# A third mask buffer, and another schedule of mask building, in a graph attention kernel

### Which function is being tuned?

```python
def gat_layer(x, adj, W, a_self, a_neigh, b):          # 8 heads, 64 features each
    feat = jnp.einsum('nf,hfo->hno', x, W)
    e = attn_self[:, :, None] + attn_neigh[:, None, :]
    e = jax.nn.leaky_relu(e, 0.2)
    e = e + -1e10 * (1.0 - adj)[None, :, :]             # the mask
    alpha = jax.nn.softmax(e, axis=-1)
    out = jnp.einsum('hnm,hmo->hno', alpha, feat) + b[:, None, :]
    ...
    return jax.nn.elu(out)
def per_graph(x, a):
    return gat_layer(gat_layer(x, a, W0, ...), a, W1, ...)
x = x + jax.vmap(per_graph)(ctx_512, _layernorm(x))     # graph attention
x = x + ffn_on_selected_rows(_layernorm(x))             # L0 ffn
x = x + cross_attention(_layernorm(x), ctx_512)         # L1 attention
x = x + gated_ffn(_layernorm(x))                        # L1 ffn
```

### What was edited?

A third mask buffer is added, and the buffer of a graph is its number modulo three. The mask of graph 2 then has a buffer that nobody uses before, and graph 3 takes the one of graph 0. The 17 operations of graph 2 move from steps 97 to 125 to steps 52 to 93; those of graph 3 from steps 129 to 157 to steps 98 to 154. No operation is added or removed.

```diff
-        mask = sb("g_mask", [P, 2, NT, N])
+        MASKS = 3
+        mask = sb("g_mask", [P, MASKS, NT, N])
@@
         def mask_at(graph, n):
-            return 12 + n if graph == 1 else 97 + 32 * (graph - 2) + n * 30 // MASK_STEPS
+            return (None, 12 + n, 52 + n * 44 // MASK_STEPS, 98 + n * 60 // MASK_STEPS)[graph]
@@
             def mask_of(graph):
                 first = graph * MASK_STEPS
-                own = mask[:, graph % 2, :, :]
+                own = mask[:, graph % MASKS, :, :]
@@
                     dve.tensor_tensor_reduce(expo[:, i % NE, :], relu_ps[i % 2][:, :],
-                                             mask[:, SEGMENTS[segment][1] % 2, i % NT, :],
+                                             mask[:, SEGMENTS[segment][1] % MASKS, i % NT, :],
                                              -1.0, BIG, ALU.add, ALU.min, neg_max[:, i % 8:i % 8 + 1]
                                              ).then_inc(expo_ready, 1)
```

### Where does the old version spend its time?

One profiled execution on the slowest core, in us unless ns is written; L12 is line 12 of the kernel. 1 busy time (PEld: TensorE's weight loads), 2 busy tenths in 40 slices (PEclk: granted clock), 3 DMA queues, 4 the chain that ended last, 5 costly groups with the idle time before them and its releaser, 6 DMA issues. The chain is left out here.

```text
span 1951.2 us, 25282 instructions
## 1 busy us (share of the span) xinstructions
PE 1828.9 (94%) x8708; PEld 1336.2 (68%) x8708; DVE 1313.8 (67%) x2725; ACT 989.7 (51%) x2084; POOL 855.0 (44%) x577
## 2 busy tenths in 40 slices
PE   5899879997698899899999999999899999999999
PEld 2444434543474688688878887888678888888887
DVE  7988999988614777678877877787543344444434
ACT  5888888886630565456555655555322121212121
POOL 0456566755010555455665576557322232322222
PEclk8999999998799999999999999999999999999999
DMA  5313121312832555555545555555201000010102
GB/s 175 127 51 97 53 78 52 102 53 82 308 115 80 174 173 173 139 144 167 157 135 179 147 147 143 182 153 179 91 16 30 20 18 32 17 33 17 33 1 87
DMA packets 84269, 202.95 MB, mean 104 GB/s; under 512 B 9648, under 2 KB 35504, under 8 KB 77360
## 3 DMA queue, kind: packets, MB, share of 16 engines
q1 hardware_dynamic: 82224, 194.19, 33.0%
q10 hardware_dynamic: 1920, 7.14, 1.0%
HBM read 119.77 MB, written 31.20 MB: 77 GB/s over the span
## 5 line engine op out<-in xcount | busy, mean ns | idle before, releaser
L1463 POOL TENSOR_SCALAR x_expo<-x_expo,x_rsums 128x512 f32<-128x512 f32 x256 | 401.7, 1575 | 350.5 <-DVE x_rsums L1738 349.1
L1634 ACT ACTIVATE x_expo<-x_score_ps,x_neg_max 128x512 f32<-128x512 f32 x256 | 176.7, 690 | 209.2 <-DVE x_neg_max L1733 209.1
L1997 POOL TENSOR_TENSOR f_z_low<-f_z,f_z_high 128x512 fp32r<-128x512 f32 x64 | 83.1, 1298 | 415.0 <-ACT f_z_high L2122 415.0
L2197 DVE SCALAR_TENSOR_TENSOR f_z<-f_up_ps,f_scale_now,f_silu 128x512 f32<-128x512 f32 x64 | 48.1, 752 | 304.5 <-PE f_up_ps L2046 304.4
L378 PEld LDWEIGHTS g_turn_ps<-ident,g_expo 128*128 128x128 f32 x1024 | 114.9, 144 | 159.9 <-DVE g_probs_t L585 122.6
L1812 DVE TENSOR_TENSOR x_probs_low<-x_turn_ps,x_probs_high 128x512 fp32r<-128x512 f32 x256 | 176.2, 689 | 54.9 <-ACT x_probs_high L1669 54.2
L476 ACT ACTIVATE g_expo<-g_expo,g_neg_max 128x512 f32<-128x512 f32 x256 | 183.4, 717 | 46.8 <-DVE g_neg_max L644 46.4
L378 PE MATMUL g_turn_ps<-ident,g_expo 128*128 128x128 f32 x1024 | 164.7, 288 | 34.6 <-DVE g_probs_t L585 31.0
L1570 PE MATMUL x_out_ps<-x_o_now,x_latent_high 128*128 128x512 f32 x512 | 192.5, 417 | 4.2 <-DVE x_res L1826 2.3
L1733 DVE TENSOR_REDUCE x_neg_max<-x_score_ps 128x1 f32<-128x512 f32 x256 | 169.7, 685 | 33.5 <-PE x_score_ps L1480 32.0
L585 DVE COPY g_probs_t<-g_turn_ps 128x512 f32<-128x512 f32 x256 | 175.0, 684 | 23.0 <-PE g_turn_ps L378 21.5
(11 more groups left out here) (274 smaller groups left out, 4175.1 us busy)
## 6 DMA issues: line engine op xcount, KB each, us to landing
x_k_stack<-x_made SPq DMA_DIRECT2D x128, 256.0 KB, 4.9
x_o_now<-o_split SPq DMA_DIRECT2D x24, 1024.0 KB, 5.1
g_neigh<-score_rows SPq DMA_DIRECT2D x64, 256.0 KB, 3.2
x_q_stack<-x_made SPq DMA_DIRECT2D x128, 128.0 KB, 2.3
x_w_now<-w_split SPq DMA_DIRECT2D x24, 640.0 KB, 4.2
o_split<-x_o_now SPq DMA_DIRECT2D x8, 1024.0 KB, 6.9
f_raw<-in_up_gate SPq DMA_DIRECT2D x16, 512.0 KB, 3.8
w_split<-x_w_now SPq DMA_DIRECT2D x8, 640.0 KB, 5.6
```

The costliest lines, as they stand in the source:

```text
L1463: pool.tensor_scalar(expo[:, n % NE, :], expo[:, n % NE, :], rsums[:, n % 8:n % 8 + 1], None, ALU.mult).then_inc(probs_ready, 1)
L1634: act.activation(expo[:, n % NE, :], score_ps[n % 2][:, :], ACT.Exp, bias=neg_max[:, n % 8:n % 8 + 1], accum_out=sums[:, n % 8:n % 8 + 1]) ...
```

### How long did it take before?

| what | value |
|---|---|
| median of 3 runs | 1958.43 us |
| the profiled execution's own time | 1953.03 us |
| its span in the trace | 1951.2 us |
| TensorE busy | 1828.9 us (94%) |
| VectorE busy | 1313.8 us (67%) |
| ScalarE busy | 989.7 us (51%) |
| GpSimd busy | 855.0 us (44%) |
| first and last L644 (mask add) start | 20.5 and 464.3 us |

### Did it help?

New time over old: 0.9921, so faster.

The changed kernel took 1943.55 us, the median of 6 runs (1940.0 to 1949.35), against 1958.72 us for the kernel before in 6 runs (1956.43 to 1960.32). The ratio is 0.9921, with a 95% interval of 0.9906 to 0.9937: 15.2 us less, where 6 were forecast. The profiled execution took 1940.0 us.

What follows compares the result with a forecast made beforehand. VectorE was taken to bound the kernel where both masks are built, steps 96 to 160. One mask moved out saves 7.2 us, late turns cost 1.5, so 5.7 us less: 1952.7 us, range 1947.5 to 1958.

Steps and rivals of the forecast that it cites:

- VectorE bounds steps 96 to 160, TensorE the steps ahead, and filling those gives 1.5 us back: Steps 96 to 160: VectorE busy 113.76 of 114 us; ahead of them TensorE bounds, and late turns cost 1.5 us.
- A mask costs 7.2 us there, and TensorE stays below VectorE: Steps 96 to 160: taking one mask out saves 7.2 us; TensorE's 94 us stay below VectorE's about 106.
- Spreading the other mask is worth nothing by itself: Steps 96 to 160: spreading graph 3's mask wider gains nothing, as VectorE is full on both sides of step 128.
- Odd long mask operations are an uncertainty of a few us either way: Mask operations of 3.52 and 2.38 us: new places mean new collisions, a few us either way, nothing in the sum.
- The feared outcome: Stretch ahead of step 96: three more long GpSimd operations met, about 3 us each, 9 us lost, about 1962 us.

### Why was the prediction too small?

The change made the kernel 15.2 us faster (1958.72 to 1943.55 us, ratio 0.9921), and 5.7 were forecast, with 1947.5 to 1958 us as the range. The direction and the place were right; the size was not, mainly because one term, the hold-ups by GpSimd, was put at nothing.

**The main cause.** In steps 96 to 160 of the graph attention VectorE sets the pace, and these steps went from 117.00 to 104.14 us in the traces. Of the 12.86 us, 7.71 are there as well when GpSimd's butterfly operations are left out of both kernels (109.97 and 102.26 us): that is mask work taken out or fitted into idle time. The other 5.15 are collisions, VectorE's mask operations held up by GpSimd's. The butterflies lengthened these steps by 7.03 us in the kernel before (117.00 against 109.97) and by 1.88 in the changed one (104.14 against 102.26).

**The forecast: VectorE bounds steps 96 to 160, TensorE the steps ahead, and filling those gives 1.5 us back.** Right. After the change VectorE was still busy 113.56 of 114 us in the one stretch, and in the other it took on 6 us of work for 0.97 us of time.

**The forecast: A mask costs 7.2 us there, and TensorE stays below VectorE.** The cost was right as work, not as time. With the butterflies left out, moving graph 2's mask alone took 5.76 us from steps 96 to 128 (55.45 to 49.69), because without any mask VectorE sat idle for 1.72 us of them. The forecast compared TensorE's 94 us with VectorE's 106 over both halves of the stretch; in the half that lost its mask, TensorE was the fuller engine (48.80 of 50 us busy, against 48.28).

**The forecast: Spreading the other mask is worth nothing by itself, because VectorE is full on both sides of step 128.** Wrong. VectorE was full ahead of step 128 only because graph 2's mask was there. With that gone, about half of graph 3's mask went there and filled most of the idle time: spreading it brought 1.96 us without butterflies (104.22 to 102.26) in the traces, of which some 1.3 are idle time filled and the rest was not traced. With butterflies it brought 5.2 us (109.35 to 104.14), as it also left the places of two of the four long collisions, the 3.52 us one among them. It was luck that the two misses nearly cancel: 5.76 + 1.96 is 7.7 us, close to the forecast 7.2.

**The forecast: Odd long mask operations are an uncertainty of a few us either way.** This is the step that failed and cost the prediction its size: collisions stood in the sum with nothing, and were worth 5.15 us in favour of the change. The trace showed operations of 3.52 and 2.38 us against 0.54 and 0.43, and they were read as noise that the new places would have as well. They are not noise: the same four operations were as long, within 0.01 us, in the kernel with only the third buffer added. They also depend on the place: with graph 3's mask begun three steps later, its first two operations no longer took 1.61 and 3.52 us; the first took 1.99 and the kernel 4.4 us less (1.2 to 7.4). The 8.1 us over the medians in steps 96 to 160 were a fixed part of the time before, and the old places were poor ones for graph 3's mask: two operations stood beside the last butterfly stage and the 4.57 us multiply. The feared outcome, more collisions in the stretch that TensorE bounds, came in small, some 1.7 us over the medians, and cost nothing that shows: steps 48 to 96 of the changed kernel took 85.80 us with the butterflies and without.

**What stays open.** The medians differ by 15.2 us, the two profiled executions by 13.0, and the fastest of all executions of each kernel by 12.6 (1952.61 and 1940.0). The changed stages explain 11.9 us (12.86 less 0.97), the other 1.1 of the two traces are small differences ahead of the first step and behind the last, and some 2 us by which the medians differ more have no cause here. The third buffer alone brought nothing (ratio 1.0015, 0.9997 to 1.0034). Within one kernel, time goes with TensorE's granted clock: of 40 executions of the kernel before, those with a mean clock of 0.981 took about 1955 us and those with 0.975 about 1962.5. One trace with a longer time, that of the third buffer alone, showed the clock lost around 620 to 640 us, long after the changed steps (0.71, against 0.91 before), and 2.84 us more in steps 0 to 48, ahead of them. The changed kernel's 6 runs had mean clocks of 0.979 to 0.985. Whether ending the graph attention earlier makes that loss rarer, or whether 6 runs were lucky, was not tested.

### What carries over to other kernels?

When an operation of the engine that sets the pace takes several times its median, look at what GpSimd runs at its end: here a `tensor_scalar` from SBUF to SBUF ended 0.28 us after a GpSimd tensor-tensor operation, every time that it began during one, and in a static schedule this is a fixed cost. Moving the operation by a few steps can lower it, or only change which operation it meets. So add to the cost of work that is moved what its operations really took in the old place, and check the new place against GpSimd's timeline. And ask whether an engine is full in a stage only because of the work that is being moved out.

### What did the runs show of the hardware?

- A VectorE `tensor_scalar` (128x512, float32, SBUF to SBUF) that begins during a GpSimd tensor-tensor operation waits for its end: 3.52 us in place of 0.54, and with the butterflies left out the same operation took 0.54. PSUM-reading copies (0.68 us) and a reduce from SBUF (0.68 us) beside the same kind of operation did not wait.
- Against GpSimd's own `tensor_scalar` operations the wait was short, and went two ways. Some mask operations that began late in one ended 0.28 us after it: in the trace of before, one begun at 202.61 took 0.63 us, beside a GpSimd operation from 201.03 to 202.96. Those that began with one, or within 0.4 us, ended well ahead of it. In the trace after, VectorE and GpSimd:

```profile
200.84 0.92 DVE L522 TENSOR_SCALAR g_mask<-x_res,g_mean_var,g_rstd 128x512 f32<-128x512 f32 x1
```

```profile
200.87 1.93 POOL L270 TENSOR_SCALAR g_low<-g_low 128x512 f32<-128x512 f32 x1 [1.03 <-ACT g_low L494]
```

VectorE's operation ended at 201.76, 1.0 us ahead of GpSimd's, and was 0.38 us over its median. The Trainium skill ("SBUF — State Buffer", section "Who interferes with whom") has the later one blocked until the other's instruction ends; by the recorded spans this pair differs from that, and the measurement stands: VectorE began 0.03 us ahead and yet was the one that took longer, while GpSimd took its usual 1.93 us. Spans on GpSimd are rough, and it was not tested further.

- Holding VectorE up also reached TensorE's clock. In the kernel before, after TensorE's 4.59 us idle time, the granted clock was 0.50, the lower of its two levels (1.2 GHz), for 3.5 us:

```profile
258.50:262.00 3.50, 3.48 (x11) 1.54 (x12) 3.50 (x10) 2.69 (x7) 0.61 (x1) 0.50 1.01 280
```

The four turns that began there took 1.11 us, in place of 0.66 for the four at 253.28. What it cost differed. Taking the butterflies out of the kernel before took 4.33 us from steps 128 to 160, and the two long operations account for 4.05 of them. With graph 2's mask alone moved, the same removal took 5.14 us (59.67 to 54.53), and the trace with butterflies has the wait of 0.98 us of VectorE for TensorE in it. That the clock, and not something else that happened then, caused this wait was not tested.
